# A graph kernel on one core: the one-hot of a group's places ahead of the step's one-hot and sum, its scaling behind them, and eight offsets in one register load

### What is the reference?

```python
h = relu(layernorm(x))
support = h @ W0
x = x + segment_sum(support[src] * edge_weight[:, None], dst) + b0
h = relu(layernorm(x))
xt = einsum('ni,rio->rno', h, W1)            # 8 relations
x = x + relu(segment_sum(xt[edge_type, dst], src) + b1)
```

### What was edited?

In every step that begins a group, `oh_p` is now made first, then the side work, `oh_m` and the sum, and then the scaled copies and the `oh_t` of the columns from the group's first on. In the sort of chunk 0 a group's `oh_p` is made two columns ahead of the group. Offsets are loaded eight at a time, and what a phase has loaded is handed to the next function.

```diff
+    OL = 8
...
-            def sort_fields(s, c, group, r):
+            def sort_places(s, c):
+
+                places, _ = ring_of(s)
+                dve.wait_ge(s_sortfree, c + (G + col0(s)))
+                V.tensor_tensor(places[:, c // G % FR, :, :], iota_g16[0:EP, :, :], over_places(pos_p[s % 2], c),
+                                ALU.is_equal).then_inc(s_ohp, 1)
+
+            def sort_values(s, c):
 
                 places, into = ring_of(s)
-                dve.wait_ge(s_sortfree, c + (G + col0(s)))
-                V.tensor_tensor(places[:, r, :, :], iota_g16[0:EP, :, :], over_places(pos_p[s % 2], c),
-                                ALU.is_equal).then_inc(s_ohp, 1)
+                group, r = c // G, c // G % FR
                 if s < CH:
                     dve.wait_ge(s_ohp, group + col0(s) // G + 1)
...
-                    tile_off[s % 3][0:1, t:t + LAG], engines=[mybir.EngineType.DVE], min_val=0,
+                    tile_off[s % 3][0:1, t:min(t + OL, TS[s])], engines=[mybir.EngineType.DVE], min_val=0,
...
-                    if back and t % LAG == 0:
+                    if back and back[1] % OL == 0:
                         got = offsets(*back)
                     if back and t % 2 == 0:
                         dve.wait_ge(s_msg, MS[back[0]] + back[1] + 2)
                     if m + 1 < NS:
-                        for c in columns_at(m, t):
-                            if c % G == 0:
-                                sort_fields(m + 1, c, c // G, c // G % FR)
-                            sort_tile(m + 1, c)
+                        here = columns_at(m, t)
+                        first = [c for c in here if c % G == 0]
+                        for c in first:
+                            sort_places(m + 1, c)
+                        for c in here:
+                            if not first or c < first[0]:
+                                sort_tile(m + 1, c)
...
                     if back:
-                        accumulate(back[0], got[t % LAG], back[1])
+                        accumulate(back[0], got[back[1] % OL], back[1])
                         if summed and back[0] == m:
                             summed(back[1] + 1)
+                    if m + 1 < NS:
+                        for c in here:
+                            if first and c >= first[0]:
+                                if c % G == 0:
+                                    sort_values(m + 1, c)
+                                sort_tile(m + 1, c)
...
+            sort_places(0, 0)
             for c in range(CP):
                 if c % G == 0:
-                    sort_fields(0, c, c // G, c // G % FR)
+                    sort_values(0, c)
                 sort_tile(0, c)
+                if c % G == G - 2 and c + 2 < CP:
+                    sort_places(0, c + 2)
                 rank_part(c)
```

More of the change, by code:

```diff
@@ L914, in steps_of_phase @@
             def steps_of_phase(m, side=None, summed=None, after=None):
+                assert m in (0, CH) or TS[m - 1] % OL == LAG
+                got = None
                 for t in range(TS[m]):
                     back = (m, t - LAG) if t >= LAG else (m - 1, TS[m - 1] - LAG + t) if m not in (0, CH) else None
-                    if back and t % LAG == 0:
+                    if back and back[1] % OL == 0:
                         got = offsets(*back)
@@ L933, in steps_of_phase, with last_sums @@
                     if back:
-                        accumulate(back[0], got[t % LAG], back[1])
+                        accumulate(back[0], got[back[1] % OL], back[1])
                         if summed and back[0] == m:
                             summed(back[1] + 1)
+                    if m + 1 < NS:
[4 more added lines that the diff above has]
+                                sort_tile(m + 1, c)
                     if after:
                         after(t)
-            def last_sums(m, summed=None):
-                got = offsets(m, TS[m] - LAG)
+                return got
+            def last_sums(m, got, summed=None):
                 for u in range(LAG):
                     t = TS[m] - LAG + u
+                    if t % OL == 0:
+                        got = offsets(m, t)
                     if u % 2 == 0:
                         dve.wait_ge(s_msg, MS[m] + t + 2)
-                    accumulate(m, got[u], t)
+                    accumulate(m, got[t % OL], t)
                     if summed:
@@ L1107, in _ @@
             buckets(CH + 1)
-            steps_of_phase(1, side=both_sides(1), after=table_part)
-            last_sums(1)
+            got = steps_of_phase(1, side=both_sides(1), after=table_part)
+            last_sums(1, got)
             for t in range(TS[1], TS[1] + TAIL):
@@ L1141, in output @@
                 V.scalar_tensor_tensor(done[:, k, :], got, 0.0, own, ALU.max, ALU.add).then_inc(s_final, 1)
-            steps_of_phase(NS - 1, summed=output)
-            last_sums(NS - 1, output)
+            got = steps_of_phase(NS - 1, summed=output)
+            last_sums(NS - 1, got, output)
         @block.tensor
```

### Where does the old version spend its time?

How to read it: one execution, slowest core, us unless ns; L and a number is a source line. 1 busy time by engine, 2 the same in 40 slices (tenths; PEclk the granted TensorE clock), 3 DMA queues, 4 the chain that set the end, 5 groups by cost and what they waited for, 6 DMA issues and landing times.

```text
span 1249.1 us, 22643 instructions
## 1 busy us (share of the span) xinstructions
PE 1014.1 (81%) x5476; PEld 744.9 (60%) x5476; DVE 1011.9 (81%) x3611; ACT 742.1 (59%) x1929; POOL 864.5 (69%) x873
## 2 busy tenths in 40 slices
PE   4589969898989679999999977787777778777775
PEld 3478847776777547777777755565545544433432
DVE  7999979999999887777777659999978876555554
ACT  4799639999899246665656259885678760000000
POOL 1687747777777677777776027777777777777774
PEclk7699969999899879999999989989899997778887
DMA  5011223333333536666666233333333333444443
GB/s 152 2 24 38 39 75 102 102 99 102 102 103 102 158 92 186 199 198 195 186 202 191 99 134 102 104 102 105 106 102 103 103 104 106 119 122 122 122 123 90
DMA packets 81117, 144.17 MB, mean 115 GB/s; under 512 B 17494, under 2 KB 55860, under 8 KB 80996
## 3 DMA queue, kind: packets, MB, share of 16 engines
q0 software_dynamic: 40096, 103.20, 30.2%
q1 hardware_dynamic: 40900, 39.55, 9.5%
HBM read 109.61 MB, written 32.99 MB: 114 GB/s over the span
## 4 chain that ended last, share of the span: by engine, by line
DVE 34%; PE 33%; POOL 10%; issue 10%; DMA 8%; ACT 4%; DVEq 1%; POOLq 0%; SPq 0%; ACTq 0%
PE bank L1253 15%; PE bank L1368 11%; POOL rows L477 10%; DVE x_sb L912 9%; DMA rows<-table,idx 8%; DVE oh_m L897 5%; DVE oh_t L845 5%; ACT oh_f L530 3%; PE bank L1234 3%; DVE oh_p L833 2%; DVE oh_m L900 2%; DVE oh_f L838 2%; DVE pos_acc L720 1%; DVEq L904 1%; DVE mask L685 1%
## 5 line engine op out<-in xcount | busy, mean ns | idle before, releaser
L477 POOL DMA_INDIRECT rows<-table,idx x784 | 767.9, 979 | 313.6 <-issue 209.7
L1253 PE MATMUL bank<-rows,oh_m 128*128 x1808 | 628.8, 443 | 170.0 <-DMA rows<-table,idx 55.6
L1253 PEld LDWEIGHTS bank<-rows,oh_m 128*128 128x128 f32 x1808 | 316.3, 208 | 312.7 <-issue 290.4
L912 DVE TENSOR_TENSOR x_sb<-x_sb,bank 128x256 f32 x904 | 371.9, 411 | 8.4 <-PE bank L1253 6.9
L1234 PE MATMUL bank<-oh_t,oh_f 125*128 125x220 bf16 (+3 forms) x2425 | 320.2, 253 | 13.5 <-ACT oh_f L530 13.0
L530 ACT ACTIVATE oh_f<-oh_p,ew_part 125x128 bf16<-125x128 f16 x800 | 304.8, 692 | 36.3 <-DVE oh_p L833 36.2
L530 ACT ACTIVATE oh_f<-oh_p,hi 125x128 f16<-125x128 f16 x400 | 269.8, 675 | 87.1 <-DVE oh_p L833 87.0
L1234 PEld LDWEIGHTS bank<-oh_t,oh_f 125*128 125x128 f16 (+1 forms) x2425 | 258.5, 119 | 94.7 <-ACT oh_f L530 15.4
L530 ACT ACTIVATE oh_f<-oh_p,lo 125x128 f16<-125x128 f16 x400 | 270.9, 677 | 0.0
L845 DVE TENSOR_SCALAR oh_t<-iota_t,pos_t 125x220 bf16<-125x220 f16 (+3 forms) x725 | 204.0, 301 | 38.4 <-PE bank L1253 37.2
L900 DVE TENSOR_SCALAR oh_m<-iota_p,local 128x128 f32<-128x128 f32 x464 | 144.8, 312 | 76.8 <-PE bank L1253 75.8
(11 more groups left out here) (175 smaller groups left out, 637.1 us busy)
## 6 DMA issues: line engine op xcount, KB each, us to landing
table<-stage SPq DMA_DIRECT2D x100, 256.0 KB, 3.0
rows<-table,idx POOLq DMA_INDIRECT x784, 2.8
table<-stage SPq DMA_DIRECT2D x25, 128.0 KB
x_sb<-in_x_dram SPq DMA_DIRECT2D x1, 3072.0 KB
out_dram<-rows SPq DMA_DIRECT2D x24, 128.0 KB
w_sb<-in_L_gnn_weight_dram SPq DMA_DIRECT2D x2, 1024.0 KB, 7.6
scattered<-pay,place POOLq DMA_INDIRECT x75, 2.6
w_sb<-in_L_gnn_weight_dram SPq DMA_DIRECT2D x1, 256.0 KB, 17.2
```

The source lines that it names most:

```text
L477: pool.indirect_dma_start(out=ring_rows(s)[:, g % RR, :], out_offset=None, in_=table[:, :], in_offset=bass.IndirectOffsetOnAxis(ap=idx[s % ...
L912: V.tensor_tensor(acc[:, ds(off, D)], acc[:, ds(off, D)], message_bank(s, t), ALU.add).then_inc(s_acc, 1)
L1253: TE.matmul(message_bank(m, t), oh_m[:, (MS[m] + t) % OR, :], rows_flat[m][:, ds(slot, D)], start=True, stop=True).then_inc(s_msg, 1)
```

### What were the times without the change?

| what | us |
|---|---|
| median of three runs | 1248.33 |
| the profiled execution, its time / its span | 1251.05 / 1249.1 |
| VectorE busy, share of the span | 1011.9 (81%) |
| TensorE busy | 1014.1 (81%) |
| GpSimd busy | 864.5 (69%) |
| ScalarE busy | 742.1 (59%) |
| gathers (L477) x784, mean of one | 0.979 |
| `oh_p` (L833) x145, mean of one | 0.550 |
| sum (L912) x904, mean of one | 0.411 |
| sort of chunk 0 / phase 0 / phase 1 and the second table / phases 2 to 4, from | 47 / 169 / 430 / 739 |

### Faster or slower?

The edit cost 2.3% of the run time.

The kernel takes 1274.22 us, the median of four runs (1273.1 to 1283.13); the kernel before, with one more run, has a median of 1248.16. The ratio of all the runs is 1.0228, with a 95% interval of 1.0191 to 1.0265: slower by 2.3%. The two medians lie 26 us apart, which is 2.1%; the means, with the run of 1283.13, lie 28 us apart.

The account below looks back on a forecast made before the run. VectorE was taken to set the end of phase 0, TensorE phase 1, gathers the rest from 755 us. Phase 0's 3.5, the sort of chunk 0's 1 and phase 1's 0.5 us off 1248.33 gave 1243.5 us, range 1239.0 to 1249.0.

Parts of the forecast that it names:

- The wait of VectorE for its own `oh_p`: In phase 0, the change removes this wait: 0.10 us back in each of 40 groups, 4 us in all.
- The sort of chunk 0 gives 1 us: Where ScalarE does not lead the chain (it has 34%), 0.10 us in each of some 12 groups: 1 us, an estimate.
- In phase 0 VectorE sets the end: The chain from 210 to 405 us runs through VectorE's work; 6 to 6.5 us of it go, 3.5 us come through.
- the wait of 4.3 us at the seam to phase 1: GpSimd's one long wait, for chunk 1's index; an earlier index can take back that wait and no more.
- A block split in two may slow two gathers where it slowed one: Phase 0, other side: 0.15 us more in each of 40 groups, 6 us, near 1250.5 us; slower by over 0.2%: 0.09.
- Half of the offset loads go, 2.5 us: In phase 0, loads are 2.3% of 195 us, 4.5 us; over the 220 steps some 2.5 us may go.
- Phase 1 gains 0.5 us: Phase 1 is TensorE's, which makes the second table beside the sums; fewer loads may give 0.5 us.
- From 755 us on the gathers set the pace: To the end GpSimd never waits over 0.3 us for TensorE; neither order nor loads touch the gathers.

### Why was the prediction wrong?

The prediction said 1243.5 us, 5 us faster; the kernel took 1274.2, 2.3% slower. The main cause: in the sort of chunk 0 the change took away a wait of VectorE of 0.10 us a group, and without it VectorE's work held up GpSimd's scatters, which the prediction left out. The 75 scatters that carry a part of chunk 0 through DRAM went from 1.231 to 1.511 us each; the last ended 21.2 us later, and the first gather came 16.3 us later. With nothing but the new order of this sort in the kernel before, it took 1.0162 of its time. With the change whole and one wait of VectorE for its own `oh_p` put back into each group of this sort, the time fell from 1274 to 1256.7 us; with a pause between two scaled copies instead, to 1254.6 us. The rest of the loss, 7.6 us, comes from the new order in phase 0, which splits VectorE's block in two and slows more gathers.

Point by point:

- The wait of VectorE for its own `oh_p` costs it 0.10 us a group, and the change gives it back. Right, as far as VectorE goes: its last operation of the sort of chunk 0 started 3.2 us sooner. But the path to the first gather did not end there. VectorE then idled 18.2 us for the data that the scatters had carried.
- The sort of chunk 0 gives 1 us. This is the step that failed. It was taken from the chain of waits, where ScalarE had 34% before the change, without asking how close behind the chain the scatters lay; a slower scatter had no term in the sum. In the kernel before, the data that they carried were asked back at 155.5 us and first used by VectorE at 164.0. The read-back itself takes 2.85 us, as seen in the kernel after, where VectorE waits for it: a slack of some 5.6 us. A delay of 21.2 us less that slack is about 16 us, what was lost.
- In phase 0 VectorE sets the end, and 6 to 6.5 us of its work go, of which 3.5 us come through. The second step that failed. GpSimd's gathers run there with never more than 0.31 us between two, and chunk 1's index comes about 3 us after the last of them in the kernel before and after alike (424.8 and 427.9; 448.7 and 451.7). The chain before named VectorE; in the middle of the phase VectorE's sums had 25.6% of it, and after the change they have 11.8% there and the gathers 13.6%. Of the wait of 4.3 us at the seam to phase 1, 4.15 us stayed, and slower gathers cost all they lost. The prediction took that wait as the most that could be gained, and did not see that the gathers alone could lengthen the phase. What VectorE's saving would have given beside gathers as quick as before, no run shows.
- A block split in two may slow two gathers where it slowed one, for 6 us in phase 0. This was the way given to the other side, and it is what happened there: the gathers' stretch grew from 256.2 to 263.8 us, 7.6 us. With the phases' order alone the kernel took 1.007 of before, and with the block whole, but behind the sum, 0.9996. Twenty-six more gathers than before lasted 1.05 us or more. The mechanism was at hand and had its price nearly right, though the time given with it, 1250.5 us, does not follow: 6 us on the forecast is 1249.5 us. It was held for unlikely, with a chance of 0.09 for any slowdown over 0.2%, and it was not carried over to the scatters, which run beside the same VectorE operations.
- Half of the offset loads go, 2.5 us. The count fell from 226 to 115, but a load of eight takes 0.597 us in the median against 0.343 us, so that the time in them (count times median) fell only from some 78 to 69 us over the whole kernel. The two orders alone sum to the whole loss (1.62% and 0.70% against 2.28%), so the loads moved nothing that could be told from noise; no run has them alone.
- Phase 1 gains 0.5 us. It changed by 0.1 us, which is nothing that can be told from noise.
- From 755 us on the gathers set the pace. Right: GpSimd's waits for TensorE stayed at 0.3 us, and from chunk 2's first gather to the last of all the time changed by 1.8 us in 498.

Which operations hold a scatter is shown, and why they can is not. In the kernel after, 15 of the 16 scatters over 2 us ended 1.05 to 1.10 us after the last of an unbroken run of three or four scaled copies, and in the kernel with the pause between two copies the five longest ended 1.05 to 1.07 us after the copy in front of the pause. The Trainium skill, "SBUF — State Buffer", section "Who interferes with whom", says that VectorE and GpSimd share a second pair of ports to SBUF, and that a VectorE instruction with two SBUF inputs contends with a GpSimd instruction that reads SBUF. That fits in part: `oh_p` and its copies read two operands in SBUF, and a scatter that met four of them lasted 2.58 us instead of 1.19. The same section says that whoever issues first gets the shared ports for the whole instruction and the other blocks. By that a scatter would wait for one operation; here it waited for the whole unbroken run, and got in where VectorE had waited 0.1 us behind a copy.

The Trainium skill, "VectorE: DVE Perf Modes", section "The DRAIN you can't avoid", says that a semaphore between VectorE operations cost nothing extra where it was measured. Here it cost something, and the measurement decides: the scaled copy that waits for `oh_p` started 0.58 us after it, and the one that waits for nothing 0.47 us after its forerunner.

What stays open is how the pause works where it does not stand between the copies. With the wait behind `oh_p` the copies still run without a gap, and yet the scatters over 2 us went from 16 to 4 or to none. A second explanation would do here: the pause shifts VectorE against the scatters, and a shift of another kind might do the same. Two things in the record speak for a part of it. In the kernel after no scatter before 73 us took over 1.41 us, though VectorE's copies ran without a gap there too; and two kernels with the same code up to 165 us, each with the wait put back in the sort of chunk 0, had scatters of 1.349 and 1.278 us. No run shifts VectorE without a pause, so how the effect divides between the two is not known. The same holds for why a pause brings back most of the loss and not all (scatters of 1.28 to 1.35 us against 1.23).

### What carries over to other kernels?

Before a wait of a busy engine is taken away, ask who uses the gap: where GpSimd issues indirect transfers beside VectorE, 25 waits of 0.1 us were worth 17 us to this kernel, and a run of VectorE operations without a gap made single transfers of 1.2 us last up to 3.1 us. A chain of waits names one engine; look also at what ends a few microseconds beside it without ever pausing, as the gathers did here, and work out its slack before counting a gain. If VectorE's long operations must meet transfers, keep them in one block: split, they slowed 63 gathers instead of 37.

### What did the runs show of the hardware?

- Of the 75 scatters, 16 lasted over 2 us in the kernel after, where VectorE made three or four scaled copies every 0.47 us and never waited for its `oh_p`; none did in the kernel before, with one pause of 0.1 us a group. Fifteen of the 16 ended 1.05 to 1.10 us after the last copy over them.
- The pause helped at both places where it was tried: behind `oh_p` or between two scaled copies, scatters of 1.28 to 1.35 us on average instead of 1.51.
- VectorE itself was not slowed by a scatter: the four copies beside one of 2.58 us took 0.54 us each, and `oh_p` took 0.550 us on average in the kernel before and 0.552 us after.
- The 25 waits of VectorE for its own result cost it about 0.10 us each: the next operation started 0.58 us after the one waited for instead of 0.47 us.
- A register load of eight words on VectorE took 0.597 us in the median, one of four 0.343 us.
